# Values and softmax sums in 64x32 array tiles, scores and projections left in 64x128 tiles

### What does this kernel compute?

```
q, k, v = x @ Wq + bq, x @ Wk + bk, x @ Wv + bv      # q and k scaled by 1/32 each
w = softmax(Qr @ Kr)                                 # per head 8192 x 8192, 64 deep
a = w @ Vr                                           # per head 8192 x 64
x = layernorm(x + a @ Wo + bo)
h = relu(x @ quantize(W1).T + b1)                    # 4096 wide, weights -1, 0, 1
x = layernorm(x + h @ quantize(W2).T + b2)
```

### What was edited?

A query tile is now 512 queries (before 1024, in two halves that took turns), and a step is still 256 keys against 512 queries, so that there are 2048 steps as before. The columns of Wq are permuted on the host so that the queries of a tile come out in plain slices. V loses its columns of ones and is half as wide. The values of a step are sixteen matmuls with 64 x 32 weights and 256 columns: two row halves, four column positions (query half and half of the value columns), and two blocks of 128 keys in turn in each. The sums are eight more, with a 64 x 32 block of ones as weights. In each PSUM bank the first 256 columns are values and the last 256 are sums; each row half of the array writes a bank of its own, and the two banks are added when they are copied out. The sums of the two key blocks land in neighbouring quarters of the partitions and are swapped and added by VectorE. The score and filler matmuls keep their 64 x 128 weights (`PIECES` is 1). The values no longer change sides between row halves, and ScalarE has lost its own wait for the values.

```diff
 NB = 4
-NP = 8
-STEPS = 64
+NP = 16
+STEPS = 32
+QSTEPS = 64
+PIECES = 1
 HSTEPS = NP * STEPS
 TOTAL = NB * HSTEPS
 DRAIN = 3
...
-RECS = 8
+RECS = 2
+NORMS = RECS + 3
...
-def value_units(s):
-
-
-    out = []
-    for p in ((s - 3) // STEPS - 1, (s - 3) // STEPS):
-        r = s - STEPS * p
-        if not (0 <= p < NB * NP and 5 <= r <= STEPS + 2):
-            continue
-        if r < 7:
-            out += [(p, 0, r - 5), (p, 1, r - 5)]
-        else:
-            g, second = (r - 3) // 2, (r - 3) % 2
-            out.append((p, g, (g + 1 + second) % 2))
-    return out
+def value_step(p, g):
+
+    return STEPS * p + (4 + g if g < 2 else 6 if g < 4 else 7 if g < 6 else g + 2)
+
+
+assert all(value_step(0, g) < g + PTR for g in range(STEPS))
+VALUES = {}
+for unit in range(NB * NP * STEPS):
+    VALUES.setdefault(value_step(unit // STEPS, unit % STEPS), []).append((unit // STEPS, unit % STEPS))
 
 
 def value_count(p, g):
 
-    return 2 * (32 * p + g) + 2 + (g == 0)
+    return STEPS * p + g + 1
...
-                top = 0 if r in (5, 6) else 3 if r in (3, 4) else 2
+                top = 3 if r in (2, 3) else 0 if r in (6, 7) else 2
...
-    V = alloc("V", [128, 8192], BF16)
+    V = alloc("V", [128, 4096], BF16)
+    ones = alloc("ones", [128, 32], BF16)
     Q = alloc("Q", [128, QR * 1024], BF16)
     PT = alloc("PT", [128, PTR * 1024], BF16)
-    o_sb = alloc("o_sb", [128, 1024], F32)
-    rec = alloc("rec", [64, 1024], F32)
+    o_sb = alloc("o_sb", [128, 512], F32)
+    u_sb = alloc("u_sb", [128, 256], F32)
+    t_sb = alloc("t_sb", [128, 256], F32)
+    rec = alloc("rec", [128, 256], F32)
...
-                def one(tile, kc, upper, out):
-                    lo = 64 * upper
-                    st, mv_ = OPERANDS[kind](G, tile, kc, lo, lo + 64)
-                    first = k == 0
-                    return e.matmul(out, st, mv_, start=first, stop=(k == n - 1), tile_position=(lo, 0))
+                def pair(kc, outs):
+                    w = 128 // PIECES
+                    for c in range(PIECES):
+                        for upper in range(2):
+                            tile, out = outs[upper]
+                            lo = 64 * upper
+                            st, mv_ = OPERANDS[kind](G, tile, kc, lo, lo + 64)
+                            last = e.matmul(out[w * c:w * c + w, :], st[:, w * c:w * c + w], mv_,
+                                            start=(k == 0), stop=(k == n - 1), tile_position=(lo, w * c))
+                    return last
...
-                    if side == 0:
-                        if k == 0:
-                            group_wait(G, 0)
-                        one(0, kc, 0, X)
-                        if k == 0:
-                            group_wait(G, 1)
-                        last = one(1, kc, 1, Y)
-                    else:
-                        one(0, kc, 1, X)
-                        last = one(1, kc, 0, Y)
+                    if k == 0:
+                        group_wait(G, 1)
+                    last = pair(kc, ((0, X), (1, Y)) if side == 0 else ((1, Y), (0, X)))
...
-                p, r = s // STEPS, s % STEPS
-                h, g, half = p // NP, r // 2, r % 2
-                if r == 0:
-                    e.wait_ge(sQ[p % QR], 32 * (p // QR + 1))
-                if p % NP == 0 and h >= 1 and r % 16 == 0:
-                    e.wait_ge(sK[r // 16], 16 * h)
+                p, g = s // STEPS, s % STEPS
+                h, pq = p // NP, s // QSTEPS
+                if s % QSTEPS == 0:
+                    e.wait_ge(sQ[pq % QR], 32 * (pq // QR + 1))
+                if p % NP == 0 and h >= 1 and g % 8 == 0:
+                    e.wait_ge(sK[g // 8], 16 * h)
                 if s == 0:
                     e.wait_ge(vEv, 2 * NPRO)
                 if s >= 2:
                     e.wait_ge(aExp, s - 1)
-                at, q = (s % 2) * 1024, (p % QR) * 1024 + half * 512
-                e.matmul(psS[:, at:at + 512], K[0:64, g * 128:g * 128 + 128], Q[0:64, q:q + 512],
-                         start=True, stop=True, tile_position=(0, 0))
-                e.matmul(psS[:, at + 512:at + 1024], K[64:128, g * 128:g * 128 + 128], Q[64:128, q:q + 512],
-                         start=True, stop=True, tile_position=(64, 0)).then_inc(pS, 1)
-
-            side_now, done_units = [0], [0]
-
-            def values(p, g, side):
-
+                at, q = (s % 2) * 1024, (pq % QR) * 1024 + (p % 2) * 512
+                w = 128 // PIECES
+                for c in range(PIECES):
+                    for u in range(2):
+                        k = g * 128 + w * c
+                        last = e.matmul(psS[w * c:w * c + w, at + 512 * u:at + 512 * u + 512],
+                                        K[64 * u:64 * u + 64, k:k + w], Q[64 * u:64 * u + 64, q:q + 512],
+                                        start=True, stop=True, tile_position=(64 * u, w * c))
+                last.then_inc(pS, 1)
+
+            def values(p, g):
 
                 h, m, fb = p // NP, g // 8, g % 8
-                if g == 0 and side == 0:
-                    if p >= 1:
-                        e.wait_ge(vO, p)
+                if g == 0 and p == 0:
+                    e.wait_ge(vInit, 2)
+                if g == 0 and p >= 1:
+                    e.wait_ge(vO, p)
                 if p % NP == 0 and h >= 1 and fb == 0:
-                    e.wait_ge(sV[m], 32 * h)
+                    e.wait_ge(sV[m], 16 * h)
                 if p == NB * NP - 1 and g >= 30:
-                    e.wait_ge(aExp, STEPS * p + 2 * g + 2)
-                if side != side_now[0]:
-                    e.wait_ge(pV, done_units[0])
-                    side_now[0] = side
-
-                def one(half, odd, upper):
-                    lo = 64 * upper
-                    v = ((2 * m + odd) * 8 + fb) * 128
-                    at = ((2 * g + half) % PTR) * 1024 + odd * 512
-                    return e.matmul(psO[:, half * 512:half * 512 + 512],
-                                    V[lo:lo + 64, v:v + 128], PT[lo:lo + 64, at:at + 512], start=(g == 0 and side == 0 and odd == 0),
-                                    stop=(g == 31 and side == 1 and odd == 1), tile_position=(lo, 0))
+                    e.wait_ge(aExp, STEPS * p + g + 1)
+
+                def weights(u, odd, half):
+                    at = ((STEPS * p + g) % PTR) * 1024 + odd * 512 + half * 256
+                    return PT[64 * u:64 * u + 64, at:at + 256]
 
                 for odd in range(2):
-                    one(0, odd, side)
-                    last = one(1, odd, 1 - side)
+                    v = fb * 512 + (2 * m + odd) * 64
+                    for half in range(2):
+                        for part in range(2):
+                            at = 64 * half + 32 * part
+                            for u in range(2):
+                                e.matmul(psO[at:at + 32, 512 * u:512 * u + 256],
+                                         V[64 * u:64 * u + 64, v + 32 * part:v + 32 * part + 32],
+                                         weights(u, odd, half),
+                                         start=(g == 0 and odd == 0), stop=(g == STEPS - 1 and odd == 1),
+                                         tile_position=(64 * u, at), skip_group_check=True)
+                for half in range(2):
+                    for odd in range(2):
+                        at = 64 * half + 32 * odd
+                        for u in range(2):
+                            last = e.matmul(psO[at:at + 32, 512 * u + 256:512 * u + 512], ones[64 * u:64 * u + 64, :],
+                                            weights(u, odd, half), start=False, stop=(g == STEPS - 1),
+                                            tile_position=(64 * u, at), skip_group_check=True)
                 last.then_inc(pV, 1)
...
-                for p, g, side in value_units(s):
-                    values(p, g, side)
+                for p, g in VALUES.get(s, ()):
+                    values(p, g)
...
-                e.wait_ge(pS, s + 1)
-                if s >= PTR:
-                    e.wait_ge(pV, value_count((s - PTR) // STEPS, (s - PTR) % STEPS // 2))
                 e.activation(PT[:, (s % PTR) * 1024:(s % PTR) * 1024 + 1024],
                              psS[:, (s % 2) * 1024:(s % 2) * 1024 + 1024], AF.Exp, scale=SOFT_SCALE
-                             ).then_inc(aExp, 1)
+                             ).then_inc(aExp, 1).wait_op(pS, s + 1, "sem-ge")
...
             def take_sums(p):
 
-                e.wait_ge(pV, STEPS * (p + 1))
+                e.wait_ge(pV, value_count(p, STEPS - 1))
                 if p >= 1:
-                    e.wait_ge(vMul, 2 * p)
-                e.tensor_copy(o_sb[:, 0:512], psO[:, 0:512])
-                e.tensor_copy(o_sb[:, 512:1024], psO[:, 512:1024]).then_inc(vO, 1)
+                    e.wait_ge(vMul, p)
+                e.tensor_copy(o_sb[:, :], psO[:, 0:512]).then_inc(vHalf, 1)
+                e.wait_ge(vHalf, p + 1)
```

(89 more changed lines are left out.)

### What does the profiler show before the change?

How to read it: one execution, slowest core, us unless ns; L and a number is a source line. 1 busy time by engine, 2 the same in 40 slices (tenths; PEclk the granted TensorE clock), 3 DMA queues, 4 the chain that set the end, 5 groups by cost and what they waited for, 6 DMA issues and landing times.

```text
span 2261.0 us, 48866 instructions; the slowest of 8 cores (2250.0 to 2261.0 us)
## 1 busy us (share of the span) xinstructions
PE 2120.8 (94%) x17712; PEld 1054.5 (47%) x17712; DVE 821.1 (36%) x1018; ACT 1938.1 (86%) x2050; POOL 119.1 (5%) x125
## 2 busy tenths in 40 slices
PE   3999999999798999999999999999999999999598
PEld 1455455545244545545344545455344545554243
DVE  1345344455576654122242222222343221132532
ACT  0799899989888999999999999999999999999000
POOL 0000010000010000000110000010120000010300
PEclk9999999999999999999999999999999999999899
DMA  9765565345766552333401111244211112242247
GB/s 164 172 137 128 115 156 136 90 110 124 193 193 172 173 154 99 99 125 104 106 15 40 52 52 59 92 127 118 71 25 52 43 43 76 90 133 90 64 162 247
DMA packets 117444, 248.68 MB, mean 110 GB/s; under 512 B 51424, under 2 KB 51680, under 8 KB 116192
## 3 DMA queue, kind: packets, MB, share of 16 engines
q1 hardware_dynamic: 113760, 224.59, 35.9%
q0 software_dynamic: 3456, 20.97, 4.6%
HBM read 218.26 MB, written 35.65 MB: 112 GB/s over the span
## 4 chain that ended last, share of the span: by engine, by line
PE 64%; ACT 19%; issue 6%; DMA 6%; DVE 4%; SPq 1%; ACTq 0%; POOL 0%; another core or an unknown queue 0%; DVEq 0%; POOLq 0%
PE psO L732 27%; ACT PT L765 19%; PE psF L638 16%; PE psS L706 10%; PE psS L683 5%; PE psS L708 5%; PE psF L683 2%; DMA wq<-qout 2%; DMA gscr<-gacc 1%; DMA Wk_sb<-Wk 1%; DMA grow<-gscr 1%; DVE x L806 1%; SPq L470 0%; DMA Wch<-W 0%; ACTq L764 0%
## 5 line engine op out<-in xcount | busy, mean ns | idle before, releaser
L765 ACT ACTIVATE PT<-psS 128x1024 bf16<-128x1024 f32 x2048 | 1936.7, 1036 | 157.6 <-PE psS L708 136.9
L732 PE MATMUL psO<-PT,V 64*128 64x512 bf16 x8192 | 1321.6, 378 | 11.5 <-DVE o_sb L896 10.6
L706 PE MATMUL psS<-Q,K 64*128 64x512 bf16 x2048 | 770.6, 376 | 39.7 <-ACT PT L765 17.5
L708 PE MATMUL psS<-Q,K 64*128 64x512 bf16 x2048 | 779.8, 381 | 0.0
L732 PEld LDWEIGHTS psO<-PT,V 64*128 64x128 bf16 x8192 | 499.9, 94 | 379.3 <-issue 138.1
L706 PEld LDWEIGHTS psS<-Q,K 64*128 64x128 bf16 x2048 | 190.7, 93 | 459.3 <-issue 412.6
L638 PE MATMUL psF<-x1T,ring 64*128 64x512 bf16 x1536 | 303.2, 377 | 6.2 <-DVE hT L809 5.4
L638 PE MATMUL psF<-ring,hT 64*128 64x512 bf16 x1536 | 277.8, 376 | 1.0 <-DVE hT L809 1.0
L903 DVE RECIPROCAL rec<-o_sb 64x128 f32<-64x128 f32 x256 | 215.5, 903 | 4.5
L708 PEld LDWEIGHTS psS<-Q,K 64*128 64x128 bf16 x2048 | 191.1, 93 | 39.3 <-issue 2.3
L809 DVE TENSOR_SCALAR hT<-psF,b1c 128x512 bf16<-128x512 f32 x106 | 74.7, 746 | 338.7 <-PE psF L638 328.5
(11 more groups left out here) (69 smaller groups left out, 800.6 us busy)
## 6 DMA issues: line engine op xcount, KB each, us to landing
ring<-wq SPq DMA_DIRECT2D x192, 512.0 KB, 3.4
Wch<-W SPq DMA_DIRECT2D x128, 512.0 KB, 6.4
wq<-qout SPq DMA_DIRECT2D x64, 256.0 KB, 5.4
Q<-qs SPq DMA_DIRECT2D x64, 128.0 KB, 4.2
x<-x POOLq DMA_DIRECT2D x16, 512.0 KB, 10.5
y<-x SPq DMA_DIRECT2D x16, 512.0 KB, 3.6
xT<-xT POOLq DMA_DIRECT2D x4, 1024.0 KB, 35.7
qs<-stg SPq DMA_DIRECT2D x32, 128.0 KB, 3.5
```

Source lines behind the costliest of these rows:

```text
L706: e.matmul(psS[:, at:at + 512], K[0:64, g * 128:g * 128 + 128], Q[0:64, q:q + 512], start=True, stop=True, tile_position=(0, 0))
L708: e.matmul(psS[:, at + 512:at + 1024], K[64:128, g * 128:g * 128 + 128], Q[64:128, q:q + 512], start=True, stop=True, tile_position=(64, 0 ...
L732: return e.matmul(psO[:, half * 512:half * 512 + 512], V[lo:lo + 64, v:v + 128], PT[lo:lo + 64, at:at + 512], start=(g == 0 and side == 0 ...
L765: e.activation(PT[:, (s % PTR) * 1024:(s % PTR) * 1024 + 1024], psS[:, (s % 2) * 1024:(s % 2) * 1024 + 1024], AF.Exp, scale=SOFT_SCALE).th ...
```

### What were the times without the change?

| | us |
|---|---|
| device time, median of 3 | 2299.6 |
| device time, the three executions | 2289.85, 2299.6, 2472.37 |
| span of the profiled execution, slowest core | 2261.0 |
| span of its eight cores | 2250.0 to 2261.0 |
| TensorE matmuls busy | 2120.8 (94%) |
| ScalarE busy | 1938.1 (86%) |
| TensorE weight loads busy | 1054.5 (47%) |
| VectorE busy | 821.1 (36%) |

### What was predicted before the run?

Between ScalarE and TensorE limits before, the attention would become TensorE-bound: 0.22 + 0.25 + 0.38 + 0.22 = 1.07 us a step against 0.99, times 2048 steps, 165 us more, 2460 us, range 2215 to 2720 us.

### Faster or slower?

Run time went up by 12.2%.

The kernel with the change takes 2554.15 us (median of four executions, 2548.68 to 2774.79), the kernel before 2294.72 us (median of four, one more than above); the ratio is 1.122, with a 95% interval from 1.112 to 1.132. It is slower by 12%. In some executions half of the cores show a lower granted clock and take longer (here the one of 2774.79 us); ratios are taken between executions without that, and of the experiment with 64x64 values, whose profiled execution had cores 4 to 7 at 0.96 against 0.99, the rows are read on core 2. The ratios of the experiments are to the kernel before as it ran beside them, 2265.35 us for the first four and 2261.15 us for the last two.

The account below looks back on a forecast made before the run.

Parts of the forecast that it names:

- The saving: Values in the attention: columns cut from 1024 to 768 per array position, at best 0.32 us for 0.43 us.
- 24 matmuls and 24 loads: Values and sums of each step: replacing four and four, estimated at 0.38 us, no real saving.
- TensorE would set the end: Attention steps: TensorE alone limits, 1.07 us a step against 0.99, 165 us more over 2048 steps.
- VectorE stay off the path: Attention: the work of VectorE was not expected to set the time; no size given.
- the price for the shapes: Each attention step: two changes, 64x128 to 64x32 and back, 0.11 us each, about 0.22 us a step.
- a sum of TensorE work alone: Each attention step on TensorE: 0.22 + 0.25 + 0.38 + 0.22 = 1.07 us.
- The way to the other side: Attention: eight tiles overlap fully, shape changes free, TensorE 0.79 us a step, ScalarE limits, about 2225 us; over 2% faster 0.27.

Follow-up runs that it names:

- the first four: Changed kernel with values of two steps together, filler between values and sums, or all 64x32 tiles; kernel before with four-piece values: 2518.26, 2824.78, 3136.56, 2643.18 us.
- the last two: Kernel before with values in two 64x64 pieces, ratio 1.146; kernel before with scores, filler and values all in 64x64 pieces, ratio 1.024.

### Why the kernel became slower, and where the prediction held

**The main cause: two changes of tile shape in each step.** TensorE stops for about 0.11 us when the width of the tiles changes, here from 64x128 to 64x32 ahead of the values and back ahead of the scores, 1918 times each (some steps have no values, some those of two). Shown by runs of other kernels. The kernel before with nothing changed but its values cut into two 64x64 pieces took 1.146 times its time; the step with one filler pair went from 0.865 to 1.093 us, 0.228 more. With four 64x32 pieces, twice as many matmuls, it was 1.093 us again, and none of the change's new layout or new work of VectorE is in either. With scores and filler cut to 64x64 too, so that no shape changes, it was 0.879 us and the whole kernel 1.024 times the time of before, with more matmuls than the first of the three. And in the changed kernel itself, filler moved between values and sums, which makes four changes of two, took the step from 0.990 to 1.220 us. The Trainium skill, TensorEngine Tiling (Array Packing), Key Properties, says that changing the tiling mode, and not just the tile, drains TensorE. These runs agree: a step with two such changes is 0.228 us longer. In the traces it is seen at the weight loads too: where the shape changes, the first load of the new shape starts 0.002 us ahead of its first matmul (median ahead of the values, changed kernel); where it does not, 0.21 us ahead, while the matmuls before it still stream (the kernel before, and the one all in 64x64). How much of the 0.11 us is this uncovered load, which reads as 0.09 us, was not taken apart.

**The saving was real, and smaller than that.** The values' columns fell from 1024 to 768 for each array position, 0.107 us at the rate of 512 columns in 0.215. So 0.865 + 0.228 - 0.107 = 0.986 us; measured 0.990. The prediction feared that 24 matmuls and 24 loads would eat this saving and put values and sums at 0.38 us. They take 0.33: with everything in 64x32 tiles, values and sums streamed in 0.22 and 0.11 us, all eight tiles side by side, and three matmuls of 256 columns on each tile are 0.32 us by that rate. The Trainium skill, TensorEngine Tiling (Array Packing), Instruction Overhead, gives some 60 cycles of overhead for each matmul; for 24 in a row at 2.4 GHz that is about 0.6 us (an estimate from that figure of the Trainium skill). The trace has 0.33 us for all of them, streaming included, so here they are not paid one after another.

**Why it reached the end of the kernel.** TensorE was already the limit in steps with two filler pairs (1.079 us, where ScalarE makes an exp every 0.90 us) and close to it with one. With 0.125 us more it became the limit in nearly all steps that have filler, some 1670 of 2048; those without stayed at 0.917 us. ScalarE's idle time ahead of its exps rose from 136.9 to 355.0 us on the page. The forecast said that TensorE would set the end and VectorE stay off the path; this held but for the steps without filler.

**The forecast of the price for the shapes was right in size.** It took 0.11 us for one change from the end of the attention of the kernel before, where the tiles go from 64 to 128 rows, so 0.22 us for a step; the runs gave 0.228. That a change of width costs what this single change of rows seemed to cost was assumed, and came out so.

**The step that failed: the sum was set against the wrong base, and a second cost was left out.** The forecast subtracted the measured step of before, 0.99 us from one exp to the next, from a sum of TensorE work alone, 1.07 us. But TensorE's own work before was 0.90 us by the same sum; the other 0.09 us are steps in which ScalarE limits, and stalls, and these did not vanish. Hence 165 us where the attention grew by 287 us (2024.7 to 2311.7) and the kernel by 259 us (2294.72 to 2554.15). On the right base the forecast's own terms would have given too much, 2048 times 0.17 us, 348 us, as they had 0.05 us too much for values and sums and charged the steps without filler too; with what was measured it is 1669 steps of 0.125 us, 209 us. That 2460 us came as close as 4% is in part luck: errors of opposite sign. And the price of the added instructions was looked for in the streaming, where it is not. It is in their supply: 126,211 instructions on a core instead of 48,866, 7.68 MB read for those of TensorE instead of 2.51, and 80.2 us from 80 to 2080 us in which TensorE waited for nothing that the profile shows, against 0.2 before. So of the 287 us about 80 are such waits, and about 209 the changes of shape, net of the saved columns. That the waits are for instructions is seen from their ends: of 42 gaps of more than 1 us between TensorE's instructions 30 end 1.15 to 1.65 us behind the end of a packet of its instructions, where 10% of moments at random do. That the supply is a limit of its own is seen in the kernel with all matmuls in 64x32 tiles: no change of shape, a step of 0.75 us while instructions last, 613 us of such waits from 80 to 2300 us (368 of its 382 long gaps end right behind a packet), and 1.386 times the time of before.

**The way to the other side** named two conditions, full overlap of the eight tiles and a free change of shape. The first was met and the second was not. Getting rid of the changes of shape by making all tiles small did not bring 2225 us either, as that last kernel shows.

**What stays open.** Taking the values of two steps together halves the changes of shape but gave only about 1% (ratio 1.112 in place of 1.122), where about 150 us were expected. Its trace shows TensorE waiting 63.5 us for ScalarE, where the changed kernel has 13.3, and about 113 us for instructions at values and sums, where that has 77. These add up to some 86 us of what was lost; it also stood at the lower granted clock for 143 us from 80 to 2350 us, the changed kernel for 102. The rest was not taken apart. Whether the waits for instructions come from other traffic on the DMA engines was not tried: in the changed kernel they are denser where traffic is dense, 28.7 us from 500 to 1000 us at 130 GB/s and 6.7 us from 1500 to 2000 us at 69 GB/s, and that is all the runs show.

### What carries over to other kernels?

Count the changes of tile shape inside the inner loop, not only the columns: each cost TensorE 0.11 us here, as much as the streaming of some 270 columns, so a narrow shape for one part of the loop pays only if it saves more than the changes into it and out of it. Then count the instructions: a loop that used up one packet of instructions (16 KB, 256 of them) about every 4.4 us (58 instructions in a step of 0.99 us) began to starve, and one that used them up faster stood still for a quarter of its time (613 us of 2220). Compare a sum of one engine's work with that engine's own work before, never with the measured period, which holds other limits and stalls.

### What did the runs show of the hardware that was not expected?

- The price of a change of shape did not depend on the number of matmuls behind it: 0.228 us a step for 8 values matmuls of 64x64 and for 16 of 64x32.
- It hides in the busy time: TensorE read as 495.73 us busy of 500 with two changes a step, and 485.44 without them, while the second kernel (all in 64x64 tiles) did 15% more steps than the first (64x64 values alone).
- Instruction packets of 16,384 bytes hardly ever followed each other closer than 3.5 us, in the changed kernel (5% of the distances were below 3.50 us, the shortest was 3.25) and in the one with all small tiles (3.49 and 3.29 us), though a packet takes 1.03 to 1.05 us. A step of the latter has some 82 TensorE instructions in 0.75 us, and so would use such a packet of 256 every 2.3 us.
- Standing still goes with a lower clock: from 80 to 2350 us (before: to its end) the granted clock was at its lower level, 1.2 GHz, for 63 us before, 102 us after, and 307 us in the kernel with all small tiles. In the changed kernel 15 of the 20 such stretches began right at or behind a gap of more than 1 us in the matmuls.
